# Attention on eight cores: the AV matmuls of a half visit are issued one step later than its scores

## What was changed

Within a block, the AV and row sums of half g=1 are issued in the next visit, between the two halves' scores; those of g=0 are issued after the scores of g=1. The last ones follow the last visit. K and V have three buffers each instead of two, and their loads are issued one visit ahead in program order. Exps, masks, matmuls and loads keep their number and size. Some waits that others cover are dropped, and two unused tiles go.

```diff
-                kb = [p2(nc.sbuf_tensor(f"a_k{i}", [128, CH], BF16)) for i in range(2)]
-                vb = [p2(nc.sbuf_tensor(f"a_v{i}", [128, 4 * HD], BF16)) for i in range(2)]
+                kb = [p2(nc.sbuf_tensor(f"a_k{i}", [128, CH], BF16)) for i in range(3)]
+                vb = [p2(nc.sbuf_tensor(f"a_v{i}", [128, 4 * HD], BF16)) for i in range(3)]
...
+                def scores(z, g, v, par, qv, kl):
+                    zz = 2 * z + g
+                    pe.waitd(kl)
+                    pe.waitd(qv)
+                    pe.wait(s_ac, scdep[z])
+                    for t in range(2):
+                        pe.call("matmul", p_sc[z][:, t * CH:(t + 1) * CH],
+                                kb[par][:, (2 * g + t) * 128:(2 * g + t + 1) * 128],
+                                qsb[z][:], start=True, stop=True, inc=(t == 1))
+                    spv = pe.ctr.v
+                    ac.wait(s_pe, spv)
+                    ac.wait(s_pe, pbdep[zz])
+                    a = ac.call("activation", psb[zz][:], p_sc[z][:], AF.Exp,
+                                scale=SCALE, bias=sb_btab[:, v:v + 1])
+                    scdep[z] = a
...
+                def avrows(z, g, par, vl, first, last):
+                    zz = 2 * z + g
+                    if exk[(z, g)] == "ve":
+                        pe.wait(s_ve, exv[(z, g)])
+                    else:
+                        pe.wait(s_ac, exv[(z, g)])
+                    pe.waitd(vl)
...
                             for vi, v in enumerate(vis):
...
+                                par = vi % 3
+                                kl, vl = kvl[vi]
+                                if vi + 1 < nv:
+                                    kvl[vi + 1] = load_kv(kvh, VISITS[vis[vi + 1]][1],
+                                                          (vi + 1) % 3)
+                                scores(0, 0, v, par, qv, kl)
+                                scores(1, 0, v, par, qv, kl)
+                                if vi > 0:
+                                    pvl = kvl[vi - 1][1]
+                                    ppar = (vi - 1) % 3
+                                    avrows(0, 1, ppar, pvl, False, False)
+                                    avrows(1, 1, ppar, pvl, False, False)
+                                scores(0, 1, v, par, qv, kl)
+                                scores(1, 1, v, par, qv, kl)
+                                avrows(0, 0, par, vl, vi == 0, False)
+                                avrows(1, 0, par, vl, vi == 0, False)
+                            par = (nv - 1) % 3
+                            vl = kvl[nv - 1][1]
+                            avrows(0, 1, par, vl, False, True)
+                            avrows(1, 1, par, vl, False, True)
```

More of the change, by code:

```diff
@@ L527, in attention @@
                 qsb = [p2(nc.sbuf_tensor(f"a_q{i}", [128, CH], BF16)) for i in range(2)]
-                kb = [p2(nc.sbuf_tensor(f"a_k{i}", [128, CH], BF16)) for i in range(2)]
-                vb = [p2(nc.sbuf_tensor(f"a_v{i}", [128, 4 * HD], BF16)) for i in range(2)]
+                kb = [p2(nc.sbuf_tensor(f"a_k{i}", [128, CH], BF16)) for i in range(3)]
+                vb = [p2(nc.sbuf_tensor(f"a_v{i}", [128, 4 * HD], BF16)) for i in range(3)]
                 psb = [p2(nc.sbuf_tensor(f"a_p{i}", [128, 2 * CH], BF16)) for i in range(4)]
                 rcs = p2(nc.sbuf_tensor("a_rc", [1, CH], F32))
-                rc1 = p2(nc.sbuf_tensor("a_rc1", [1, CH], F32))
-                rc2 = p2(nc.sbuf_tensor("a_rc2", [1, CH], F32))
                 bcs = p2(nc.sbuf_tensor("a_bc", [128, CH], F32))
@@ L539, in attention, with load_kv @@
                 qdep = [0, 0]
-                kdep = [0, 0]
-                vdep = [0, 0]
+                kdep = [0, 0, 0]
+                vdep = [0, 0, 0]
                 scdep = [0, 0]
-                scdep_ve = [0, 0]
                 pbdep = [0, 0, 0, 0]
+                exv = {}
+                exk = {}
                 avdep = [0, 0]
                 rwdep = [0, 0]
-                rw_bc_dep = [0, 0]
                 rcs_dep = 0
                 bcs_dep = 0
+                def load_kv(kvh, pos, par):
+                    gd.wait(s_pe, kdep[par])
+                    kl = [gd.dma(out=kb[par][0:64, :],
+                                 in_=sc_k[kvh // 2, pos, 0,
+                                          64 * (kvh % 2):64 * (kvh % 2) + 64, :]),
+                          gd.dma(out=kb[par][64:128, :],
+                                 in_=sc_k[kvh // 2, pos, 1,
+                                          64 * (kvh % 2):64 * (kvh % 2) + 64, :])]
+                    gd.wait(s_pe, vdep[par])
+                    vl = gd.dma(out=vb[par][:].rearrange("p (a d) -> p a d", a=4),
+                                in_=sc_v[kvh, pos].rearrange("(a p) d -> p a d", p=128))
+                    return kl, vl
@@ new lines, in scores @@
+                def scores(z, g, v, par, qv, kl):
[13 more added lines that the diff above has]
+                    scdep[z] = a
+                    if v in DIAG:
+                        ve.wait(s_ac, a)
+                        mv = 0
+                        for t in range(2):
+                            kt = 2 * g + t
+                            mv = ve.call("tensor_mul",
+                                         psb[zz][:, t * CH:(t + 1) * CH],
+                                         psb[zz][:, t * CH:(t + 1) * CH],
+                                         sb_cm4[:, kt * CH:(kt + 1) * CH])
+                        exv[(z, g)] = mv
+                        exk[(z, g)] = "ve"
+                    else:
+                        exv[(z, g)] = a
+                        exk[(z, g)] = "ac"
@@ new lines, in avrows @@
+                def avrows(z, g, par, vl, first, last):
+                    zz = 2 * z + g
+                    if exk[(z, g)] == "ve":
+                        pe.wait(s_ve, exv[(z, g)])
+                    else:
+                        pe.wait(s_ac, exv[(z, g)])
+                    pe.waitd(vl)
+                    if first:
+                        pe.wait(s_ve, avdep[z])
+                        pe.wait(s_ve, rwdep[z])
+                    for t in range(2):
+                        kt = 2 * g + t
+                        pe.call("matmul", p_av[z][:],
+                                vb[par][:, kt * 128:(kt + 1) * 128],
+                                psb[zz][:, t * CH:(t + 1) * CH],
+                                start=(first and t == 0), stop=(last and t == 1),
+                                inc=False)
+                        pe.call("matmul", p_rw[z][0:1, :], sb_onesb[:, 0:1],
+                                psb[zz][:, t * CH:(t + 1) * CH],
+                                start=(first and t == 0), stop=(last and t == 1))
+                    pbdep[zz] = pe.ctr.v
+                    kdep[par] = pe.ctr.v
+                    vdep[par] = pe.ctr.v
+                    qdep[z] = pe.ctr.v
@@ L560, in attention @@
                                 gd.wait(s_pe, qdep[z])
[L561 to L568, removed]
@@ L569, in attention @@
-                            for vi, v in enumerate(vis):
[L570 to L645, removed]
@@ new lines, in attention @@
+                                qv.append(gd.dma(
+                                    out=qsb[z][0:64, :],
+                                    in_=sc_q[2 * (h // 2),
+                                             64 * (h % 2):64 * (h % 2) + 64,
+                                             qb * CH:(qb + 1) * CH]))
+                                qv.append(gd.dma(
+                                    out=qsb[z][64:128, :],
+                                    in_=sc_q[2 * (h // 2) + 1,
+                                             64 * (h % 2):64 * (h % 2) + 64,
+                                             qb * CH:(qb + 1) * CH]))
@@ new lines, in attention @@
+                            kvl = {}
+                            kvl[0] = load_kv(kvh, VISITS[vis[0]][1], 0)
+                            for vi, v in enumerate(vis):
+                                par = vi % 3
[14 more added lines that the diff above has]
+                                avrows(1, 0, par, vl, vi == 0, False)
@@ L653, in attention @@
                                 pe.wait(s_ve, rv)
-                                pe.wait(s_ve, rw_bc_dep[z])
                                 bv = pe.call("matmul", p_rw[z][:, :], sb_onesf[0:1, :],
@@ L660, in attention @@
                                 cv = ve.call("tensor_copy", bcs[:], p_rw[z][:, :])
-                                rw_bc_dep[z] = cv
+                                rwdep[z] = cv
                                 ve.wait(s_ve, cv)
```

## The program it belongs to

```python
xn = layernorm(x)                                  # x: 2 x 4096 x 4096, f32
# attention: 32 query heads, 8 key/value heads, head size 128
qkv = einsum('bsd,od->bso', xn, w_qkv)
q, k = rope(q), rope(k); k, v = repeat(k, 4), repeat(v, 4)
scores = einsum('bhqd,bhkd->bhqk', q, k) * 128 ** -0.5
scores = where(causal, scores, finfo.min)
attn = softmax(scores)
out = einsum('bhqk,bhkd->bhqd', attn, v)
attn_out = einsum('bso,do->bsd', out, w_o)
# feed-forward part: a dense matmul with bias, plus two low-rank terms (one gated)
return x + attn_out + (xn @ kernel + bias + lora(xn))
```

## Baseline

| | before |
|---|---|
| time, median of 3 (lowest, highest) | 5686.42 us (5472.85, 5870.3) |
| profiled execution, own time | 5474.47 us |
| its span (slowest core, 7) | 5472.9 us |
| spans of the 8 cores | 5399.3 to 5472.9 us |
| PE busy over the span | 4127.8 us (75%) |
| ACT busy, DVE busy | 946.2 us (17%), 1070.6 us (20%) |
| attention (first to last AV matmul) | 1999.9 to 4225.5 us |
| PE busy, granted clock, 2300 to 2860 us | 399.62 of 560 us, 0.87 |
| PE busy, granted clock, 4240 to 5472 us | 1048.42 of 1232 us, 0.94 |

### Profiler output for the unedited kernel

The page is one execution under the profiler, slowest core; times in us unless marked ns, Lnnn a source line. Parts: engine busy times, 40 slices in busy tenths (PEclk is TensorE's granted clock), DMA queues, the critical chain, the costliest instruction groups (busy, mean ns, idle before and its releaser), DMA issues.

```text
span 5472.9 us, 43021 instructions; the slowest of 8 cores (5399.3 to 5472.9 us)
## 1 busy us (share of the span) xinstructions
PE 4127.8 (75%) x16144; PEld 1528.3 (28%) x16144; DVE 1070.6 (20%) x1490; ACT 946.2 (17%) x849; POOL 511.8 (9%) x790
## 2 busy tenths in 40 slices
PE   2334999499879977777777777777776799569999
PEld 0011444144334421111111111111111344224334
DVE  2343222010012221111111111111111010002222
ACT  2231000000000013333333333333333000000000
POOL 0000000000000011111111111111111000000000
PEclk8666999799989998888888888888888899789999
DMA  9995231632376620000000000000000655545664
GB/s 151 165 165 156 89 105 50 130 112 81 81 120 96 95 45 27 27 26 23 27 27 27 27 27 26 26 27 26 27 27 21 106 96 96 114 82 124 137 137 114
DMA packets 419978, 419.67 MB, mean 77 GB/s; under 512 B 60352, under 2 KB 380096, under 8 KB 419392
## 3 DMA queue, kind: packets, MB, share of 16 engines
q0 software_dynamic: 212352, 223.93, 24.6%
q1 hardware_dynamic: 207424, 192.98, 11.6%
HBM read 495.46 MB, written 83.89 MB: 106 GB/s over the span
## 4 chain that ended last, share of the span: by engine, by line
PE 64%; DMA 11%; DVE 9%; ACT 9%; another core or an unknown queue 4%; issue 3%; SPq 0%; DVEq 0%; ACTq 0%; POOL 0%; POOLq 0%
PE kv_p L86 16%; PE a_rw L81 11%; PE a_av L86 10%; ACT a_p L81 8%; PE w_p L86 8%; PE q_p L86 8%; DMA f_at<-sc_at 4%; DVE a_rc L81 4%; PE f_p L86 4%; DMA lkv_x<-xTkv 3%; PE a_s L86 2%; DMA sc_xkv<-lkv_o 2%; PE a_s L81 2%; DVE f_s L81 1%
## 5 line engine op out<-in xcount | busy, mean ns | idle before, releaser
L81 ACT ACTIVATE a_p<-a_s,p_btab 128x1024 bf16<-128x1024 f32 x768 | 814.5, 1111 | 2948.7 <-PE a_s L81 2948.5
L86 PE MATMUL a_av<-a_p,a_v 128*128 128x512 bf16 x1536 | 642.0, 418 | 417.2 <-ACT a_p L81 299.2
L81 PE MATMUL a_rw<-a_p,p_onesb 128*1 128x512 bf16 x1536 | 626.2, 408 | 0.0
L86 PE MATMUL f_p<-f_k,f_x 128*128 128x512 bf16 x2048 | 459.0, 383 | 70.6 <-DMA f_bs<-bsT 41.9
L86 PE MATMUL kv_p<-kv_w,kv_x 128*128 128x512 bf16 x1984 | 441.1, 380 | 83.7 <-DMA kv_w<-wvT 83.7
L86 PE MATMUL q_p<-q_x,q_w 128*128 128x512 bf16 x1984 | 440.8, 380 | 61.1 <-DMA q_x<-sc_xkv 61.1
L86 PE MATMUL kv_p<-kv_x,kv_w 128*128 128x512 bf16 x1984 | 440.2, 380 | 44.5 <-DMA kv_x<-sc_xkv 44.5
L86 PE MATMUL w_p<-w_w,p_attn 128*128 128x512 bf16 x1984 | 441.1, 380 | 40.2 <-DMA w_w<-woT 40.2
L81 DVE TENSOR_TENSOR a_p<-a_p,p_cm 128x512 bf16<-128x512 bf16 x256 | 97.5, 422 | 1685.8 <-ACT a_p L81 1685.8
L86 PEld LDWEIGHTS a_av<-a_p,a_v 128*128 128x128 bf16 x1536 | 148.6, 97 | 909.0 <-issue 909.0
L86 PE MATMUL a_s<-a_q,a_k 128*128 128x512 bf16 x768 | 318.0, 414 | 13.0 <-DMA a_k<-sc_k 13.0
(11 more groups left out here) (91 smaller groups left out, 2048.1 us busy)
## 6 DMA issues: line engine op xcount, KB each, us to landing
kv_x<-sc_xkv SPq DMA_DIRECT2D x16, 4096.0 KB, 14.0
lkv_x<-xTkv POOLq DMA_DIRECT2D x8, 4096.0 KB, 44.0
sc_xkv<-lkv_o SPq DMA_DIRECT2D x64, 512.0 KB, 3.5
q_w<-wqT POOLq DMA_DIRECT2D x16, 2048.0 KB, 19.0
w_w<-woT POOLq DMA_DIRECT2D x8, 4096.0 KB, 25.9
f_k<-kern POOLq DMA_DIRECT2D x8, 4096.0 KB, 31.9
a_k<-sc_k POOLq DMA_DIRECT2D x384, 64.0 KB, 2.1
a_v<-sc_v POOLq DMA_DIRECT2D x192, 128.0 KB, 2.8
```

The lines of the kernel that those rows point to most:

```text
L81: getattr(eng, m)(*aa, **kk).then_inc(s, st)
L86: getattr(eng, m)(*aa, **kk)
```

## A guess before measuring

The prediction took TensorE's waits for exps and masks in attention to be all on the path: 5473 - 417 + 45 = 5101 us, plus 20 us for AV at the lower clock, 5120 us; range 5060 to 5400 us.

## Measured

The kernel now needs 8.9% less time.

The kernel after the change took 4988.82 us (median of 10 runs, 4977.92 to 5436.2) where the kernel before took 5521.02 us (median of 10, 5468.71 to 5883.12). The ratio is 0.9112 with the 95% interval 0.9100 to 0.9123: faster by 8.9%, about 484 us. The profiled execution took 4990.84 us.

What follows compares the result with a forecast made beforehand.

Steps and rivals of the forecast that it cites:

- faster, and by removing these waits: Attention stage: eight AV and row-sum matmuls (2.51 us) cover two exps (2.12 us) and masks; faster by over 2%, chance 0.90.
- the size of the waits: Attention stage: TensorE's waits before AV, 299.2 us for exp and 118.0 us for masks, all 417.2 us on the path.
- the clock term: Behind the block boundary: AV now runs there at the lower clock, adding 20 us.
- the start of a block: In 32 blocks, third and fourth blocks of scores wait for the first two exps: up to 1.4 us each, 45 us.
- the end of a block: Reciprocal, broadcast and new queries after the last AV: the same as before, with the clock at 0.50.
- the buffers, the early loads and the dropped waits: Attention's K and V: third buffers and dropped waits save nothing measurable; K and V come one visit early.
- the way to a slower kernel: Denser TensorE granted 0.50 clock through half the attention stage: about 650 us more, kernel about 5770 us; slower, chance 0.04.

## Looking back

### Why the prediction had the right cause and too small a gain

The main cause of the outcome is that TensorE no longer waits, 384 times, for the exp or the mask of scores it has only just made. From the start of the last score matmul to the start of the AV behind it attention spent 571.2 us before the change and 80.9 us after. When the old order was kept but AV read the exps of the half before, so that only this wait was gone, the kernel took 4995.41 us (one execution) against some 5463 us before, nearly the time of the changed kernel (4988.82 us).

- **Right: faster, and by removing these waits.** Idle time of TensorE before AV went from 417.2 us (299.2 for exp, 118.0 for masks) to 0.0. The argument was that 2.51 us of older AV and row sums cover the 2.12 us of two exps, and the mask too; no AV waited in any of the 384 halves.
- **Wrong, about half of the error: the size of the waits.** The forecast took off the 417 us of idle time on record. What counts is the distance between starts beyond that of two unhindered matmuls, and it is 483 us less after the change. The record's idle time starts at the modelled end of a matmul, 0.38 us after its start, while the next could start after 0.22 us. With about 0.16 us for each of 384 waits that is some 63 of the 66 us missed. The Trainium skill (Perfetto Trace Analysis, Tensor Engine Instruction) says that the end of a TensorE instruction in a profile is an estimate and not an observation. This case agrees, as score matmuls of 0.38 us on record follow each other every 0.22 us. The Trainium skill (TensorE: Matmul & The Clock Gate, "Wait — 56ns, not 53.3ns?") gives 215.7 ns from start to start for 512 columns at full clock. The median of score matmuls here is 216 ns.
- **Wrong, the other half: the sign of the clock term.** The forecast added 20 us for AV at the lower clock behind the block's end, and took the block's end as unchanged. Instead AV and row sums cost 80 us less than before, and block ends (from the last row sum to the next block's first scores) 27 us more: 53 us gained, a miss of 73 us. Two things were overlooked. First, the mask waits themselves brought the clock down from 1.00 to 0.50 before a block was finished, in 26 to 30 of 32 blocks on each core. With the masks left out of the old kernel this happened in none, and AV and rows took 40 us less; with the last visit of each block put back into the old order it happened in 27 to 30 again, and they took 35 us more. Second, after a block's start the clock stayed at 0.50 for 7.3 us under the old order and 5.0 us under the new. Leaving out the masks did not change that (7.4 us). Keeping the old order but letting AV read the exps of the half before brought it to 3.9 us. So the masks have no part in it, and the new order is not needed for it; the waits for exp at a block's start are the likely cause.
- **Right in size, partly by luck: the start of a block.** The forecast put 45 us on scores that wait for the first exps. Scores that follow scores cost 43 us more, but only about 30 us of that are these waits (16.1 us as idle time on record), 0.94 us a block where up to 1.4 us were allowed; about 13 us are score matmuls at the 0.50 level, which the forecast did not count.
- **Nearly right: the end of a block.** It was taken as unchanged, but it costs 0.9 us more a block (27 us). 15 us of that are a longer wait: the reciprocal of the first head runs beside the other head's last four matmuls, and these, no longer slowed, hide less of it (40.3 us in all blocks, 59.2 us before). 12 us are the float32 broadcasts. The clock now falls 2 to 5 us after the last row sum, and the first broadcast of a block ran at 0.50 (2.04 us) in 24 of 32 blocks, against 11 before; in the others it took 1.09 us. The second ran at 0.50 in all blocks, before and after.
- **Right, as far as it was tried: the buffers, the early loads and the dropped waits are worth nothing.** With the third buffers and early loads alone, in the old order, the time was 1.0015 of the kernel before (0.9992 to 1.0038). The dropped waits were not tried alone, nor was the new order with two buffers.
- **Did not come: the way to a slower kernel,** a lower clock for a denser TensorE. From 2665 to 2680 us of the profile after, TensorE is busy for all 15 us with a clock of 1.00.

Put together for the stage: 483 - 43 + 80 - 27 = 493 us, where the trace has 2238.2 - 1745.8 = 492 us. The forecast had 417 - 45 - 20 = 352 us, so 5120 us stood where 4989 us was measured (the other stages took 9 us more). The range ended only 60 us below the forecast, less than either of the two misses.

What stays open is what exactly brings the clock back sooner after a block's start. It took 7.3 us with waits for exp in every half, 5.0 us in the new order, which keeps some waits of scores there, and 3.9 us in the old order with all waits on exps gone. So fewer waits went with a sooner rise, but in the last of these the end of the block ahead was longer too, and no run changed the waits at the start alone.

### What to carry to other kernels

Price a wait of TensorE by the distance from the last matmul's start to the next one's, less the distance that two unhindered matmuls keep, and not by the idle time on record: over 384 short waits the difference was 66 us. Before adding up what waits are worth, look at the granted clock behind them: here two waits of 1.8 to 1.9 us at the end of each block also slowed the matmuls after them. And issuing the consumer one step late on the same engine hid a producer on another, where the step (2.51 us) was longer than the producer's work (2.12 us); extra buffers for loads that TensorE waited for only once, 13 us, added nothing.

### What the hardware showed that was not expected

Behind two waits of 1.8 to 1.9 us, with matmuls before, between and behind them, TensorE's clock went from 1.00 to 0.50 before the block was finished, in 26 to 30 of 32 blocks on each core (clock 0.98 in the stretch with the waits, 0.62 in the 4 us behind it). Without the masks, waits of 0.94 us in every half visit, about every 4.5 us, were followed by such a fall in no block. And the loss is partly paid back: when the last visit was put back into the old order, 35 us were lost in the block and 27 us came back at its end. 17 us of these are a shorter wait for the reciprocal, which runs beside the slowed matmuls; 9 us are broadcasts, as a fall before the end of a block often meant that the clock was back at 1.00 for the first of them. Timelines of a block's first broadcast, before and then after:

```profile
2881.14 1.09 PE L81 MATMUL a_rw<-a_rc,p_onesf 1*128 1x512 f32 x2 [1.70 <-DVE a_rc L81]
```

```profile
2686.32 2.04 PE L81 MATMUL a_rw<-a_rc,p_onesf 1*128 1x512 f32 x2 [2.34 <-DVE a_rc L81]
```
